# Router logits from eight extra projection columns, in a fused attention and mixture-of-experts kernel

## The diff under test

Everything the router needs is linear in the row of H after the residual, up to the row's scale, so the logits are taken from products that the kernel makes anyway. G is router_w times norm_weight, with its mean over the 256 features subtracted, so that a row's own mean drops out. W_p, the projection, gets eight more columns, Wp G; H gets eight more columns per tile, U. U is first filled with (the transposed first norm) times G, times the row's standard deviation, plus a constant for the biases; the projection then adds its 264 columns to H and U in one residual add, and the logits are U times the row's second scale plus router_b, two POOL operations. The transposes of the second norm's rows, their copies by ACT and the logit copy by DVE go; the six router products of a pair (twelve matmul instructions) read xnT instead, and stand ahead of the value mixing in the odd round (for the first two pairs, in round 0). Setting up G, Wp G and the constant takes some small matmuls and DVE operations in the first rounds.

Along with it: the first norm's statistics move from the start of the even round to between its row maxima, copy and residuals, the second norm's from the start of the odd round to behind the row maxima; POOL's add of the bias moves to the odd round; the first norm is applied in the odd round instead of the even one; the second norm and its weight are applied, and the rows stored, one round later than before. In the selection, slots count from 1, and the second offset matmul is replaced by a second scan.

```diff
@@ residual, projection and logits
-                dve.tensor_tensor(H4[0:A, p, r, :], H4[0:A, p, r, :], bank(project_bank(p, r))[0:A, 0:D], ALU.add)\
+                dve.wait_ge(u_ready, RT * p + r + 1)
+                dve.tensor_tensor(HL[0:A, p, r, :], HL[0:A, p, r, :], bank(project_bank(p, r))[0:A, 0:DL], ALU.add)\
...
-                    mm = pe.matmul(bank(project_bank(p, r))[0:A, 0:D], yT[:, p % 2, k, r * A:(r + 1) * A], W_p[:, k, :],
+                    mm = pe.matmul(bank(project_bank(p, r))[0:A, 0:DL], yT[:, p % 2, k, r * A:(r + 1) * A], W_p[:, k, :],
...
-            def transposes2(p, c, free):
-                if c == 0:
-                    pe.wait_ge(xn2_ready, RT * p + RT)
-                pe.wait_ge(*free)
-                for r in range(RT):
-                    mm = pe.transpose(bank(7 - c)[:, r * A:(r + 1) * A], xn2[0:A, p % 2, r, c * 128:(c + 1) * 128],
-                                      ident[0:A, 0:A])
...
+            def route(n):
+                pe.wait_ge(router_ready, 2)
+                pe.wait_ge(xnT_ready, 2 * n + 2)
+                if n >= 2:
+                    pe.wait_ge(u_ready, RT * (n - 1))
+                at_bank, at_col = route_place(n)
                 for r in range(RT):
                     for k in range(KD):
-                        mm = pe.matmul(bank(7)[0:A, r * NE:(r + 1) * NE], xn2T[:, k, r * A:(r + 1) * A], rw_s[:, k, :],
+                        mm = pe.matmul(bank(at_bank)[0:A, at_col + r * NE:at_col + (r + 1) * NE],
+                                       xnT[:, n % 2, k, r * A:(r + 1) * A], G[:, k, :],
                                        start=(k == 0), stop=(k == KD - 1))
...
+            def router_part(n):
+                dve.wait_ge(route_done, n + 1)
+                dve.wait_ge(spread_ready, n + 1)
+                at_bank, at_col = route_place(n)
+                for r in range(RT):
+                    dve.scalar_tensor_tensor(U[0:A, n, r, :], bank(at_bank)[0:A, at_col + r * NE:at_col + (r + 1) * NE],
+                                             spread[0:A, n % 3, r:r + 1], bpe[0:A, D:DL], ALU.mult, ALU.add)\
+                       .then_inc(u_ready, 1)
...
+            def logits(p):
...
+                pool.tensor_tensor(mine, U[0:A, p], scale, ALU.mult).then_inc(scaled, 1)
+                pool.wait_ge(scaled, p + 1)
+                apart(pool)
+                pool.tensor_tensor(mine, mine, bias, ALU.add).then_inc(logit_ready, 1)
@@ TensorE, a round
+                if b == 0:
+                    route(0)
+                    route(1)
+                    router_projection()
+                if b == 1:
+                    router_bias()
...
                 if has_s:
                     key_scores(b, 3)
+                if u == 1 and n >= 1 and n + 1 < NPAIR:
+                    route(n + 1)
...
-                if u == 1 and has_p:
-                    for c in range(KD):
-                        transposes2(n - 1, c, ...)
                 if has_s and b != B - 1:
                     mix_values(b, 0)
                     mix_values(b, 1)
-                if u == 1 and has_p and b != B - 1:
-                    route(n - 1)
@@ DVE, a round
-                if u == 0 and n + 2 < NPAIR:
-                    ln1_stats_of(n + 2)
-                if u == 1 and has_p:
-                    ln2_stats_of(n - 1)
...
                 if has_r:
                     row_max(b + 1, 4)
+                if has_ln1 and b >= 0:
+                    ln1_rows(n + 2, range(2))
+                if has_r:
                     copy_mT(b + 1)
+                if u == 1 and has_p:
+                    ln2_stats_of(n - 1)
...
+                if u == 1 and n >= 1 and n + 1 < NPAIR:
+                    router_part(n + 1)
                 if u == 0 and has_p:
-                    for r in range(RT):
+                    for r in range(2):
                         residual(n - 1, r)
+                if has_ln1 and b >= 0:
+                    ln1_stats_of(n + 2, range(2, RT))
+                if u == 0 and has_p:
+                    residual(n - 1, 2)
                 if has_s:
                     heads_out(b, 0)
                     heads_out(b, 1)
@@ ACT, a round
-                if u == 0 and 0 < n + 2 < NPAIR:
+                if b == -2:
+                    ln1_apply(1)
+                if u == 1 and 0 <= n and n + 2 < NPAIR:
                     ln1_apply(n + 2)
-                if u == 1 and 0 <= n - 1 < NPAIR and b != B - 1:
-                    ln2_apply(n - 1)
+                if u == 0 and 0 <= n - 2 < NPAIR:
+                    ln2_apply(n - 2)
@@ selection, TensorE
-            pe.matmul(bank(1)[:, 1:2], kf("earlier_seg"), tk[:, 3:4], start=True, stop=True).then_inc(off_done, 1)
-            pe.wait_ge(cnt2_ready, 3)
-            pe.matmul(bank(2)[:, 0:1], kf("earlier_seg"), tk[:, 5:6], start=True, stop=True).then_inc(off_done, 1)
+            pe.matmul(bank(1)[:, 1:3], kf("earlier_seg"), tk[:, 2:4], start=True, stop=True).then_inc(off_done, 1)
```

More of the change, by code:

```diff
@@ L59 @@
 PADC = PAIR + 4
+DL = D + NE
 BIG0 = T - 128
 SMALL = 65
+SCRATCH = 2 * T + 6
 SK = 28
@@ L207, in build @@
         R = cut(R_ARENA, SEGT)
-        GT, EQ, CUM, SEL, POS = [cut(R_ARENA, SEGT) for _ in range(5)]
+        GT, EQ, CUM, SEL, POS = [cut(R_ARENA, SEGT + (i == 2)) for i in range(5)]
         top_half, low_half = SEL, POS
@@ L232, in sb1 @@
                 return early.enter_context(nc.sbuf_tensor(name, shape, dt))
[L234 to L237, removed]
+            W_s = sb1("W_s", [128, 3, KD, D])
+            W_q, W_k, W_v = [W_s[:, i] for i in range(3)]
+            W_p, W_pT = sb1("W_p", [128, KD, DL]), sb1("W_pT", [128, KD, D])
+            bpe = sb1("bpe", [128, DL])
+            bvB, bpB = sb1("bvB", [128, KD, A]), sb1("bpB", [128, KD, A])
             emb = sb1("emb", [128, NG, D])
@@ L291, in build @@
             "st_done", "exp_done", "causal_done", "pv_done", "rs_sum", "yT_ready", "proj_done", "resid_ready")]
-        t2_done, xn2T_ready, logit_done, logit_ready = [sem(n) for n in (
-            "t2_done", "xn2T_ready", "logit_done", "logit_ready")]
+        wpT_in, router_sum, router_ready = [sem(n) for n in ("wpT_in", "router_sum", "router_ready")]
+        spread_ready, route_done, u_ready, scaled, logit_ready = [sem(n) for n in (
+            "spread_ready", "route_done", "u_ready", "scaled", "logit_ready")]
         h_stored = sem("h_stored")
@@ L337, in load_pair @@
             i = [first <= p < last for first, last in HP].index(True)
-            queue.dma_start(H4[0:HROWS, p], h0[:, p * RT:(p + 1) * RT, :]).then_inc(h_in[i], 16)
+            queue.dma_start(HL[0:HROWS, p], h0[:, p * RT:(p + 1) * RT, :]).then_inc(h_in[i], 16)
         @block.sync
@@ L416, in _ @@
                     store_h(n - 1)
-                if u == 1 and 0 <= n - 1 < NPAIR:
-                    store_xn(n - 1)
+                if u == 1 and 0 <= n - 2 < NPAIR:
+                    store_xn(n - 2)
+            store_xn(NPAIR - 1)
             sp.wait_ge(h_stored, 16 * NPAIR)
@@ L487, in add_bp @@
                 for r in range(RT):
-                    pool.tensor_tensor(H4[0:A, n, r, :], H4[0:A, n, r, :], bpe[0:A, :], ALU.add).then_inc(bp_added, 1)
+                    pool.tensor_tensor(H4[0:A, n, r, :], H4[0:A, n, r, :], bpe[0:A, 0:D], ALU.add).then_inc(bp_added, 1)
             def scale2(p):
@@ L503, in scale2 @@
                 apart(pool)
+                logits(p)
                 pool.tensor_tensor(shift2[0:A, :], shift2[0:A, :], rs2[0:A, :], ALU.mult).then_inc(shift2_ready, 1)
+            def logits(p):
+                if p == 0:
+                    pool.wait_ge(row_in, 16)
+                    apart(pool)
+                mine = L[0:A, RT * p:RT * p + RT, :]
+                scale = rs2[0:A, :].rearrange("p (r o) -> p r o", o=1).to_broadcast([A, RT, NE])
+                bias = rb_s[0:A, :].rearrange("p (o e) -> p o e", o=1).to_broadcast([A, RT, NE])
+                pool.tensor_tensor(mine, U[0:A, p], scale, ALU.mult).then_inc(scaled, 1)
+                pool.wait_ge(scaled, p + 1)
+                apart(pool)
+                pool.tensor_tensor(mine, mine, bias, ALU.add).then_inc(logit_ready, 1)
             def norm_weight(p):
@@ L548, in _ @@
                 if u == 0:
-                    if n + 2 < NPAIR:
+                    if b < 0 and n + 2 < NPAIR:
                         rstd1(n + 2)
@@ L556, in _ @@
                         zero_future(b, 0)
+                        zero_future(b, 1)
+                    if 0 <= n - 2 < NPAIR:
+                        norm_weight(n - 2)
+                    if has_s:
+                        zero_future(b, 2)
+                        zero_future(b, 3)
+                    if b >= 0 and n + 2 < NPAIR:
+                        rstd1(n + 2)
+                else:
+                    if has_s:
+                        zero_future(b, 0)
                     if 0 <= n + 1 < NPAIR:
@@ L580, in _ @@
```

(138 more changed lines are left out.)

84 lines of the change are left out of this document (39 added, 45 removed).

## The computation

```python
h = concat(patch_embedding(x), txt)                 # 32 x 165 tokens, D = 256
h = h + attention(layernorm(h)) @ Wp + bp           # 16 heads, causal, every fourth key masked
z = layernorm(h)                                    # rows of the feed-forward input
xn = z * rsqrt(mean(z * z) + eps) * norm_weight
logits = xn @ router_w.T + router_b                 # 8 experts
gates, idx = top_k(softmax(logits).T, tokens // 8)  # each expert picks 660 tokens
ye = gelu(xn[idx] @ fc1.T + b1) @ fc2.T + b2        # per expert
out = h + scatter_add(ye * gates) / max(gate_sums, 1e-9)
```

## Baseline

| what | value |
|---|---|
| median of 3 runs | 832.5 us (829.48 to 835.09) |
| the profiled execution, its span | 832.7 us, 831.0 us |
| PE, DVE, ACT, POOL busy | 739.2, 566.7, 397.2, 384.1 us |
| steady rounds, each 50 us from 150 to 400 us: PE, DVE, ACT, POOL busy | 49.4 to 49.6, 36.6 to 37.8, 25.2 to 25.9, 25.2 to 25.7 us |
| query matmuls from 150 to 400 us | 160, 8 to a round: 20 rounds in 250 us |
| 460 to 480 us: PE busy, granted clock | 6.09 of 20 us, 0.62 |
| 480 to 500 us: PE busy, granted clock | 3.40 of 20 us, 0.50 |
| 600 to 700 us: PE busy, granted clock | 100.00 of 100 us, 1.00 |

### Profiler output for the unedited kernel

One profiled execution on the slowest core, in us unless ns is written; L12 is line 12 of the kernel. 1 busy time (PEld: TensorE's weight loads), 2 busy tenths in 40 slices (PEclk: granted clock), 3 DMA queues, 4 the chain that ended last, 5 costly groups with the idle time before them and its releaser, 6 DMA issues. The chain is left out here.

```text
span 831.0 us, 18782 instructions
## 1 busy us (share of the span) xinstructions
PE 739.2 (89%) x6840; PEld 670.2 (81%) x6840; DVE 566.7 (68%) x1343; ACT 397.2 (48%) x858; POOL 384.1 (46%) x534
## 2 busy tenths in 40 slices
PE   6989999999999999999997412499999999999994
PEld 4878888888888888888875311399999999999994
DVE  1357778677686776776765377857788787787461
ACT  0334464454544554545543264045737558376470
POOL 4243464554544645546434342304735637356334
PEclk9999999999999999999998655569999999999998
DMA  9765766866747756568560522102345343443122
GB/s 311 202 100 93 112 111 110 141 109 113 108 94 113 117 93 88 106 100 122 97 101 20 185 77 95 33 1 84 59 127 148 42 135 59 124 100 40 33 29 33
DMA packets 80584, 82.38 MB, mean 99 GB/s; under 512 B 35705, under 2 KB 73575, under 8 KB 80236
## 3 DMA queue, kind: packets, MB, share of 16 engines
q1 hardware_dynamic: 66988, 64.96, 39.4%
q0 software_dynamic: 11840, 11.12, 8.3%
q10 hardware_dynamic: 1664, 5.09, 2.0%
HBM read 34.59 MB, written 16.22 MB: 61 GB/s over the span
## 5 line engine op out<-in xcount | busy, mean ns | idle before, releaser
L631 POOL DMA_INDIRECT out<-r_arena x48 | 81.3, 1695 | 116.3 <-DVE r_arena L1594 104.4
L535 POOL TENSOR_SCALAR_AFFINE_SELECT r_arena<-r_arena 126x660 f32<-126x660 f32 x128 | 97.0, 768 | 51.6 <-ACT r_arena L695 51.3
L695 ACT ACTIVATE r_arena<-ps_all 126x660 f32<-126x660 f32 x128 | 92.2, 720 | 57.5 <-PE ps_all L924 56.2
L1298 DVE TENSOR_REDUCE mx<-ps_all 128x4 f32<-128x504 f32 (+1 forms) x160 | 104.8, 668 | 15.8 <-PE ps_all L901 14.5
L1309 DVE RECIPROCAL r_arena<-ps_all 128x165 f32<-128x165 f32 x64 | 76.1, 1189 | 57.3 <-PE ps_all L939 57.3
L1616 DVE TENSOR_TENSOR hT_lo<-r_arena,hT_hi 128x330 fp32r<-128x330 f32 x128 | 63.3, 501 | 40.7 <-ACT r_arena L803 40.7
L901 PE MATMUL ps_all<-Kp,Qp 96*65 96x56 f32 (+1 forms) x512 | 90.6, 293 | 0.0
L618 POOL DMA_INDIRECT xe<-xn_rows,r_arena x48 | 60.3, 1255 | 62.4 <-issue 35.7
L924 PE MATMUL ps_all<-Qp,Kp 98*126 98x166 f32 x512 | 84.6, 288 | 4.5 <-ACT r_arena L695 2.9
L801 ACT ACTIVATE hT_hi<-ps_all,vec_s 128x330 fp32r<-128x330 f32 x128 | 68.9, 538 | 38.2 <-PE ps_all L1166 37.3
L1166 PE MATMUL ps_all<-xeT_hi,W_hi 128*128 128x330 f32 x256 | 83.5, 326 | 1.1 <-DVE xeT_lo L1608 1.1
(11 more groups left out here) (182 smaller groups left out, 1699.5 us busy)
## 6 DMA issues: line engine op xcount, KB each, us to landing
H<-w SPq DMA_DIRECT2D x16, 1024.0 KB, 5.8
Qp<-q_hi SPq DMA_DIRECT2D x64, 166.0 KB, 3.9
Kp<-k_hi SPq DMA_DIRECT2D x128, 63.0 KB, 4.0
Qp<-q_lo SPq DMA_DIRECT2D x32, 166.0 KB, 4.6
out<-H SPq DMA_DIRECT2D x16, 330.0 KB
xn_rows<-r_arena SPq DMA_DIRECT2D x16, 330.0 KB
Kp<-k_lo SPq DMA_DIRECT2D x64, 63.0 KB, 4.0
H<-h SPq DMA_DIRECT2D x11, 336.0 KB, 3.9
```

The lines of the kernel that those rows point to most:

```text
L535: pool.affine_select(PT[0:S, g, :, :], PT[0:S, g, :, :], [[0, 4], [STEP - 1, T]], ALU.is_ge, 0.0, base=STEP - 2, channel_multiplier=-STEP) ...
L631: pool.indirect_dma_start(rows_out, bass.IndirectOffsetOnAxis(tok[0:A, e % NTB, a:a + 1], 0), yw[0:A, a, :], None, bounds_check=NTOK - 1, ...
L695: act.activation(PT[0:S, g, :, :].rearrange("p (k h) t -> p k h t", k=2), pair[:, :, :, 0:T], ACT.Exp, scale=float(HD) ** -0.5).then_inc(e ...
L1298: dve.tensor_reduce(dst, src, AX.X, ALU.max).then_inc(max_ready, 1)
```

## Timing with the edit

Faster: a run takes 3.0% less time than it did.

| | before | after |
|---|---|---|
| median | 832.56 us (829.48 to 835.09, 4 runs) | 808.35 us (804.25 to 809.98, 4 runs) |
| ratio, 95% interval | | 0.9703 [0.9676, 0.9730] |
| span of the profiled execution | 831.0 us | 808.2 us |
| PE, DVE, ACT, POOL busy | 739.2, 566.7, 397.2, 384.1 us | 722.6, 577.4, 384.6, 399.3 us |

The account below looks back on a forecast made before the run. It took TensorE to bound the steady rounds until the packing queue holds a round near 12.1 us. Sum: 832.5 - 12 - 7 - 1 + 3 = 815.5 us, range 807 to 824.

Parts of the forecast that it names:

- Steady rounds: Steady attention rounds: a pair of rounds falls from 25 to 24.2 us, 0.8 less, times 15 pairs: 12 us saved.
- the queue of packing transfers: Steady attention rounds: SyncE's packing transfers and row maximum release the next key scores, holding a round near 12.1 us.
- TensorE shows almost no idle time.: Steady attention rounds: TensorE is busy 49.4 of 50 us, so removed work counts until another loop closes first.
- The end of attention: After the last residual add: last logits come about 4 us after its start instead of 11.07, 7 us saved.
- The selection: Selection: second matmul round trip (0.59 us and waits) goes, a scan under the first comes; about 1 us saved.
- The setup: First rounds: about 20 setup matmuls at 0.11 us, two routes pulled into the first round, small waits; 3 us added.
- The strongest case against: Routes ahead of mixing delay head outputs 1.33 us in 14 odd rounds, small waits in even: about 845 us; slower 0.04.

## Review

### Why the prediction was right, and where its terms were off

**Main cause.** The kernel became 24.2 us faster (832.56 to 808.35 us) mainly because the odd attention round went from 13.29 to 11.62 us: rounds 2 to 28 took 19.4 us less. Two things did it, and they add. Taking the second norm's statistics from in front of the row maxima is the larger: with them put back alone the odd round took 0.88 us more at full clock and the kernel 824.91 us, 16.6 us more, of which 11.4 us are this wait for VectorE in 13 rounds and most of the rest falls of the clock, five in that trace and one in the kernel after. The six removed transposes are the smaller: put back alone, on TensorE only, they took 0.61 us a pair and 7.0 us (815.37 us). With both put back a pair took 25.44 us against 25.51 before, and the kernel 832.15 us, the time of before. Outside these rounds the change costs 6.6 us in front and gains 9.5 us before the softmax, 1.7 us of it one more odd round, and 0.6 us in the selection.

**The forecast, 815.5 us with 807 to 824, held, by 1.35 us at its lower end.** The two causes were named in advance. That the number fell inside the range was partly luck: the rounds gave 7.4 us more than forecast, and a setup that cost 3.6 us more stood against it; with the setup as forecast the time would have been about 804.7 us, outside. Term by term:

- *Steady rounds, -12 us forecast, -19.4 us measured.* The mechanism was right, that transposes cost TensorE time and that the statistics hold back the low part of q (q_lo) and with it the round. The size was off in two steps. The pair was taken as 25 us, from 160 query matmuls in 250 us; the starts of the query matmuls, one round to the next, give 13.29 + 12.22 = 25.51 us, and the 11.75 us that the forecast left for the other half of the pair were 12.26 us. A count over a window is good to a round at each edge; here it was 0.51 us a pair off, a third of the 1.57 us gained. And a round was taken to be held near 12.1 us by the queue of packing transfers, an estimate that no row was worked into. The odd round came to 11.62 us, and with one more transfer of 0.68 us in that queue the rounds at full clock did not move, but for one in which another issue in the queue took twice as long; the queue's room there was about 1.2 us. The pair came to 23.94 us, where 24.2 was forecast: the new pair was well estimated, the old one was not.
- *"TensorE shows almost no idle time."* Before the change PE shows 247.23 of 250 us busy from 150 to 400 us, and yet some 0.8 us of every odd round was waiting for DVE. The weight loads (PEld) show it: they waited 8.0 us for row maxima and q_lo in this stretch, of which 1.5 us are waits in the row of PE, and none in the kernel after. They were busy 213.97 us before and 223.22 us after, with PE at 247.23 and 250.00 (columns: window, its length, then busy us and counts of PE, PEld, DVE, ACT, POOL, granted clock, DMA share, GB/s). Before:

```profile
150.00:400.00 250.00, 247.23 (x2775) 213.97 (x2764) 185.73 (x434) 126.80 (x272) 127.20 (x231) 1.00 0.65 106
```

  After:

```profile
150.00:400.00 250.00, 250.00 (x2897) 223.22 (x2897) 203.51 (x481) 128.64 (x273) 147.09 (x283) 1.00 0.72 114
```

  The Trainium skill, page "Trainium Kernel Development and Optimization", section "Performance Expectations", says that matmul busy time is a bad metric for how close a kernel is to its roofline and that the busy share of the weight loads is a good one. The trace agrees on the first: PE was idle for 2.77 us of this stretch, less than the 8.0 us of waiting. The weight loads were idle for 36.03 us, but still for 26.78 us in the kernel after, so that their idle time is not all to be gained.
- *The end of attention, -7 us forecast.* From the last residual add to the last logit operation 11.07 us became 4.27 us, 6.8 us less; about 4 us was forecast for what remains. The stretch from round 29 to the softmax gained 9.5 us; it also holds one more odd round (1.67 us), and the last 1.0 us stays open.
- *The selection, -1 us forecast, -0.64 us measured* from the softmax's first maximum to the slots. The part that the change touches, from the first scan to the slots, went from 5.50 to 4.14 us, 1.36 less; the softmax and the search in front of it took 0.72 us more, whose cause stays open.
- *The setup, +3 us forecast, +6.6 us measured*, 1.35 us before round 0 and 5.27 us in rounds 0 and 1. The forecast counted about 20 small matmuls at 0.11 us, 2.2 us, which left 0.8 us for two pairs' router products and all waits; in round 0 these products alone, 24 matmuls, take 2.4 us and the projection's 8 take 1.0 us. Not foreseen: behind them the granted clock stands at 0.54 from 62.8 to 70.0 us. With that work spread over the round, round 0 took 15.53 instead of 17.67 us, but with the work in one piece and the six transposes put back it took 16.55 us.
- *The strongest case against, router products ahead of the mixing that delay everything behind them.* It did not happen: the odd round got shorter by 1.67 us with the products there, and the two parts put back account for all but 0.07 us of the pair. But the danger was real. In the kernel before, the products behind the mixing gave VectorE time: in the even round that follows, the head outputs ended 0.73 us after its start, so that the first norm's statistics could stand in front of the row maxima there, the first of which began at 2.24 us. In the kernel after, the head outputs end 2.04 us into the even round, and the first row maximum begins at 2.26 us because the change moves those statistics away too. No run puts them back; the second norm's, equally long, cost the odd round 0.88 us. Kernel before, then after (the even round from 251.99):

```profile
255.13 1.37 PE L862 MATMUL ps_all<-xnT,W_s 128*128 128x166 f32 x8
255.53 0.33 DVE L1313 TENSOR_TENSOR r_arena<-ps_all,r_arena 128x165 f32<-128x165 f32 x1
...
255.87 1.07 DVE L1246 BATCH_NORM_STATS2 st<-H 110x6 f32<-110x256 f32 x3
...
257.37 0.68 DVE L1298 TENSOR_REDUCE mx<-ps_all 128x4 f32<-128x504 f32 x1
```

```profile
253.70 0.33 DVE L1366 TENSOR_TENSOR r_arena<-ps_all,r_arena 128x165 f32<-128x165 f32 x1
...
254.25 0.68 DVE L1351 TENSOR_REDUCE mx<-ps_all 128x4 f32<-128x504 f32 x1 [0.22 <-PE ps_all L921]
```

### What to carry to other kernels

Look at what stands in front of the short operations that let the busiest engine reuse its buffers: work that nobody needs yet (here 1.5 us of statistics) belongs behind them, into a wait that the engine has anyway. A share of busy time near one did not show the loss; the waits of the weight loads did. When a piece of work moves, ask whose slack it had been. Take a loop's period from the starts of one instruction in successive rounds, not from a count over a window. An estimate of a second bound that is to cap a gain is worth one test: lengthen the suspected loop a little and see whether the period moves.

### What the hardware showed unexpectedly

TensorE's granted clock fell from 1.00 (2.4 GHz) to about half (1.2 GHz) where the profile shows the engine busy all the time. In the kernel after it was 1.00 and PE busy 3.20 of 3.20 us from 59.6 to 62.8 us, with 24 and then 8 matmuls of eight columns one behind the other, and 0.54 from 62.8 to 70.0 us. In the odd round from 94.96 us on, with PE busy 13.29 of 13.29 us, it fell to 0.82 from 103 to 105 us and 0.58 from 105 to 108.2 us, right behind transposes, key scores and the router's twelve eight-column matmuls; that round took 13.29 us, the other odd ones 11.62. With the statistics put back in front, a round with such a fall took 14.15 us and one without 12.50 us, so that one fall costs about 1.65 us.

In the kernel after, the other odd rounds from round 5 on hold the same matmuls in the same order and show no fall, and the kernel before, which has the twelve behind the mixing, shows none in its trace from 60 to 400 us (1.00). The traces differ: with the statistics in front five of the 13 odd rounds have a fall, with statistics and transposes two, with the transposes alone one. What decides in which round the clock falls was not tested, and that the eight-column matmuls cause it is not shown.

The Trainium skill, page "TensorE: Matmul & The Clock Gate", section "What's actually happening", says that the clock is set by how busy TensorE has been recently. By the profile's busy time these traces do not show that, as it was full in the round from 94.96 us, in which the clock fell; but ends of matmuls are modelled in it, so no run here shows whether the rule holds.
